# A fused transformer kernel whose stages outside the attention work by token halves

### What is the reference?

```python
x = x + xattn0(layernorm(x), itok, ctx_2048, ctx_2048, ctx_2048)   # routed by token id
x = x + ffn0(layernorm(x), gate_cp, up_cp, down_cp)
x = x + xattn1(layernorm(x), ctx_2048, Wq, bq, Wkv, bkv, Wp, bp)
x = x + ffn1(layernorm(x), sw1, swg, sw2, rw1, rwg, rw2, Wg, Wdown, Wup, biases)

# xattn0: 4 experts of 256 hidden units, expert = token id // 3125
g = silu(h @ Wg[e].T); u = h @ Wu[e].T; out = where(expert_ids == e, (g * u) @ Wd[e].T, out)
# ffn0: 256 -> 1024 -> 256; the three weights are cubic splines through control points
down_w(silu(gate_w(h)) * up_w(h))
# xattn1: 16 heads of 16; q, k, v and the probabilities quantised to 8 bits
attn = softmax(q @ k.T); out = fq_unsigned(attn) @ v @ Wp + bp
# ffn1: shared expert plus the 8 best of 16 experts (latent 64, hidden 128)
shared = (x @ sw1.T * relu(x @ swg.T)**2) @ sw2.T
p = top-8 of sigmoid(x @ Wg.T) + biases, normalised * 2.5
acc = sum_e w[:, e] * ((xl @ rw1[e].T * relu(xl @ rwg[e].T)**2) @ rw2[e].T)   # xl = x @ Wdown.T
out = shared + acc @ Wup.T
```

### What was edited?

Norm, residual and moments become items of their own for each half. In the routed layer and in the feed-forward layer the blocks go half by half: first the eight hidden blocks of half 0, then those of half 1 (`part(j)`). The residual add, moments, scales and transposes of half 0 for the next norm are placed behind given blocks of half 1, and so are queries 0 and 1 and the quantisation of half 0's queries. Half 1's follow after the last block, in the first of the two layers between the key and value items. Behind the attention, norm, router, latent projection and top-8 choice are done per half, one after the other. The 32 expert steps go through all 16 experts for half 0 and then for half 1; the router's weights are broadcast in 32 loads of 256 KB into eight buffers (before: 16 of 512 KB into four), and half 0's output is computed between half 1's expert steps. The attention's buffers `pu` and `pT` and the query weights move to other addresses, and the query weights are loaded behind the routed layer (before: behind the feed-forward layer).

```diff
...
-NW = 4
+NW = 8
...
 def schedule():
-    order = [("norm", 0, n) for n in range(4)]
+    order = []
+    for h in range(2):
+        order += [("scale", 0, h), ("norm", 0, 2 * h), ("norm", 0, 2 * h + 1)]
     order += [("z", j) for j in range(3)] + [("spline", 0)]
+    behind = {7: [("resid", 1, 0)], 8: [("moments", 1, 0)], 9: [("scale", 1, 0)], 11: [("norm", 1, 0)], 12: [("norm", 1, 1)],
+              23: [("resid", 2, 0)], 24: [("moments", 2, 0)], 25: [("scale", 2, 0)], 26: [("norm", 2, 0)], 27: [("norm", 2, 1)],
+              28: [("vturn", 0), ("vturn", 1), ("query", 0)], 29: [("query", 1)], 30: [("quant", 0)]}
     for j in range(16):
         if j + 3 < 16:
             order.append(("z", j + 3))
         order.append(("y", j))
         if 1 + j < 12:
             order.append(("spline", 1 + j))
-    order += [("key", n) for n in range(4)] + [("value", 0), ("value", 1)]
-    order += [("norm", 1, n) for n in range(4)] + [("value", 2), ("value", 3), ("gu", 16)]
+        order += behind.get(j, [])
+    order += [("resid", 1, 1)] + [("key", n) for n in range(4)] + [("moments", 1, 1), ("value", 0), ("value", 1), ("scale", 1, 1)]
+    order += [("value", 2), ("value", 3), ("norm", 1, 2), ("norm", 1, 3), ("gu", 16)]
     for j in range(16, 32):
         if j + 1 < 32:
             order.append(("gu", j + 1))
         order.append(("y", j))
-        if j == 29:
-            order += [("vturn", 0), ("vturn", 1)]
-    order += [("norm", 2, n) for n in range(4)] + [("query", n) for n in range(4)]
+        order += behind.get(j, [])
+    order += [("resid", 2, 1), ("moments", 2, 1), ("scale", 2, 1), ("norm", 2, 2), ("norm", 2, 3), ("query", 2), ("query", 3)]
     order += [("oturn", n) for n in range(4)] + [("proj", n) for n in range(4)]
-    order += [("norm", 3, n) for n in range(4)]
-    order += [("router", 0), ("latent", 0), ("latent", 1), ("gu", 32), ("wturn", 0), ("wturn", 1), ("gu", 33)]
+    order += [("norm", 3, 0), ("norm", 3, 1), ("router", 0), ("latent", 0)]
+    order += [("norm", 3, 2), ("norm", 3, 3), ("router", 1), ("latent", 1)]
+    order += [("gu", 32), ("wturn", 0), ("gu", 33), ("wturn", 1)]
     return order
...
+def part(j):
+    return j % 16 // 8, j % 8
...
+            def rows_out(h):
+                sp.wait_ge(S["drained"], drained(FIRST[("wturn", h)]))
+                sp.dma_start(half(wrow, h), half(wT[:, :], h)).then_inc(S["wrow_out"], 16)
+            rows_out(0)
             sp.wait_ge(S["wrow_out"], 16)
-            for e in range(NE):
-                if e >= NW:
-                    sp.wait_ge(S["scaled"], 2 * (e - NW + 1))
-                sp.dma_start(wb[e % NW][:, :], wrow[e:e + 1, :].broadcast_to((P, T))).then_inc(S[f"wb_in{e % NW}"], 16)
+            for k in range(HALVES):
+                h, w = k // NE, k % NW
+                if k == NW:
+                    rows_out(1)
+                if k == NE:
+                    sp.wait_ge(S["wrow_out"], 32)
+                if k >= NW:
+                    sp.wait_ge(S["scaled"], k - NW + 1)
+                sp.dma_start(wb[w][:, :], half(wrow[k % NE:k % NE + 1, :], h).broadcast_to((P, HALF))).then_inc(S[f"wb_in{w}"], 16)
...
-            pool.wait_ge(S["q_ready"], 1)
             for q in range(2):
+                pool.wait_ge(S["q_ready"], q + 1)
                 queries(0, q)
             scales(0, 0)
...
-            def root(layer):
-                act.wait_ge(S["variance"], 2 * layer + 2)
-                if layer == 0:
+            def root(layer, h):
+                act.wait_ge(S["variance"], 2 * layer + h + 1)
+                if layer + h == 0:
                     act.wait_ge(S["zeroed"], 1)
-                act.activation(std[:, :], mv[:, :, 1], ACT.Sqrt, bias=eps[:, :]).then_inc(S["std_ready"], 1)
-            def normalise_rest(layer):
-                act.wait_ge(S["scales_ready"], layer + 1)
-                for t in range(4, NT):
+                t = slice(4 * h, 4 * h + 4)
+                act.activation(std[:, t], mv[:, t, 1], ACT.Sqrt, bias=eps[:, :]).then_inc(S["std_ready"], 1)
+            def normalise_rest(layer, h):
+                act.wait_ge(S["scales_ready"], 2 * layer + h + 1)
+                for t in (4 * h + 2, 4 * h + 3):
                     act.activation(xn[:, t, :], X[:, t, :], ACT.Identity, scale=rstd[:, t:t + 1],
                                    bias=shift[:, t:t + 1]).then_inc(S["norm_rest"], 1)
...
+                if kind == "scale":
+                    root(*entry[1:])
+                    normalise_rest(*entry[1:])
+                    if entry[1:] == (0, 1):
+                        act.wait_ge(S["ctx_in"], 16)
+                        copy(ch[:, :, :], craw[:, :, :], "ctx_high")
+                elif kind == "norm":
                     norm_highs(entry)
-                    if q == 3 and layer == 0:
+                    if entry[1:] == (0, 3):
                         late_constants()
                         controls(0)
                 elif kind in ("z", "gu"):
...
+            def scale(layer, h):
+                t = slice(4 * h, 4 * h + 4)
+                dve.wait_ge(S["std_ready"], 2 * layer + h + 1)
+                own.link(dve.reciprocal(rstd[:, t], std[:, t]))
+                dve.scalar_tensor_tensor(shift[:, t], mv[:, t, 0], -1.0, rstd[:, t],
                                          ALU.mult, ALU.mult).then_inc(S["scales_ready"], 1)
-                for t in range(4):
+                for t in (4 * h, 4 * h + 1):
                     dve.tensor_scalar(xn[:, t, :], X[:, t, :], mv[:, t, 0:1], rstd[:, t:t + 1],
                                       ALU.subtract, ALU.mult).then_inc(S["norm_ready"], 1)
...
-                dve.wait_ge(S["summed"], 16 * layer + 15 + h)
+                dve.wait_ge(S["summed"], 16 * (layer - 1) + 8 * (h + 1))
                 for b in (2 * h, 2 * h + 1):
                     o = X[:, 2 * b:2 * b + 2, :].rearrange("p t d -> p (t d)")
                     ins = dve.tensor_tensor(o, o, bank[4 + b], ALU.add)
-                    own.mark(ins) if b < 3 else ins.then_inc(S["residual"], 1)
-                own.wait()
-                if h:
-                    dve.wait_ge(S["residual"], layer + 1)
...
+            def quantise(h, groups):
+                t = slice(4 * h, 4 * h + 4)
+                qg = qraw[:, t, :].rearrange("p t (h d) -> p t h d", d=HD)
+                own.wait()
+                own.link(dve.tensor_scalar(qs[:, t, 0:HEADS], qmax[:, t, :], 0.25 / 127.0, 1e-8, ALU.mult, ALU.max))
+                own.mark(dve.tensor_scalar(nqs[:, t, 0:HEADS], qs[:, t, 0:HEADS], -1.0, None, ALU.mult))
+                own.link(dve.reciprocal(qrs[:, t, :], qs[:, t, 0:HEADS]))
+                own.link(dve.tensor_scalar(qrs[:, t, :], qrs[:, t, :], 0.25, None, ALU.mult))
+                for a, b in groups:
+                    own.link(dve.tensor_tensor(qg[:, :, a:b, :], qg[:, :, a:b, :],
+                                               qrs[:, t, a:b].unsqueeze(3).broadcast_to((P, NT // 2, b - a, HD)), ALU.mult))
+                    dve.tensor_scalar(qint[:, t, a * HD:b * HD], qraw[:, t, a * HD:b * HD], MAGIC, -MAGIC,
+                                      ALU.add, ALU.add).then_inc(S["q_ready"], 1)
...
+            add_projection(0)
+            moments(0)
+            add_projection(1)
+            scale(3, 0)
+            moments(1)
+            for q in range(2):
+                norm_lows(("norm", 3, q))
+            scale(3, 1)
+            logits(0)
+            latent_lows(0)
+            for q in (2, 3):
+                norm_lows(("norm", 3, q))
+            choose(0)
+            logits(1)
+            latent_lows(1)
+            shared_product(0)
+            weights_out(0)
+            choose(1)
+            shared_product(1)
+            weights_out(1)
...
+            def final(q):
+                if q % 2:
+                    pe.wait_ge(S["res_ready"], q)
+                pe.wait_ge(S["acc_low"], q // 2 + 1)
+                pe.wait_ge(S["low_ready"], 18)
+                o = [bank[4 + q // 2][:, t * D:(t + 1) * D] for t in range(2)]
                 for t in range(2):
-                    mm3(bank[q][:, t * D:(t + 1) * D], both(sh_h, sh_l, ALL, cols((2 * q + t) * P)),
-                        both(s2h, s2l, ALL), t == 0, False, group=False)
+                    mm3(o[t], both(sh_h, sh_l, ALL, cols((2 * q + t) * P)), both(s2h, s2l, ALL), t == 0, False, group=False)
+                for t in range(2):
+                    mm = mm3(o[t], both(ah, al, ALL, cols((2 * q + t) * P)), both(wuh, wul, ALL), False, True, group=False)
+                mm.then_inc(S["final"], 1)
...
                 pe.wait_ge(S["scaled"], k + 1)
-                pe.matmul(bank[4 + k % 2], e2[:, k // 2, :, :].rearrange("p a b -> p (a b)"), hp[k % 4],
-                          start=k < 2, stop=k >= HALVES - 2, skip_group_check=True).then_inc(S["expert_sum"], 1)
-            pe.wait_ge(S["acc_low"], 2)
-            for q in range(4):
```

(156 more changed lines are left out.)

233 lines of the change are left out of this document (102 added, 131 removed).

### What did one profiled run look like?

The page is one execution under the profiler, slowest core; times in us unless marked ns, Lnnn a source line. Parts: engine busy times, 40 slices in busy tenths (PEclk is TensorE's granted clock), DMA queues, the critical chain, the costliest instruction groups (busy, mean ns, idle before and its releaser), DMA issues.

```text
span 501.3 us, 8761 instructions
## 1 busy us (share of the span) xinstructions
PE 405.6 (81%) x2696; PEld 282.4 (56%) x2696; DVE 353.3 (70%) x522; ACT 295.5 (59%) x477; POOL 196.2 (39%) x347
## 2 busy tenths in 40 slices
PE   1779999697999946368878888888888569999995
PEld 1557779686878836134444444444444458666664
DVE  4777765547863378599989999999999266533333
ACT  3534341632222244388988989899889634766640
POOL 1665631304330011763333334434333700387760
PEclk9989999797999989555565555555565577999998
DMA  8710000000000039299999999999999500553402
GB/s 292 320 65 20 1 1 1 1 0 0 1 2 0 1 74 213 39 159 188 181 185 193 189 181 193 187 185 191 185 195 189 85 1 1 200 184 133 160 2 84
DMA packets 148472, 56.18 MB, mean 112 GB/s; under 512 B 137040, under 2 KB 145104, under 8 KB 147808
## 3 DMA queue, kind: packets, MB, share of 16 engines
q1 hardware_dynamic: 148448, 55.87, 50.8%
HBM read 21.19 MB, written 1.11 MB: 45 GB/s over the span
## 4 chain that ended last, share of the span: by engine, by line
PE 47%; DVE 21%; DMA 13%; issue 11%; ACT 5%; POOL 2%; SPq 0%; DVEq 0%; POOLq 0%; ACTq 0%
DMA pT<-pu 11%; DVE smax L1011 8%; PE psum L1128 7%; PE psum L1129 6%; PE psum L1130 6%; PE psum L1415 5%; PE psum L1177 5%; PE psum L1394 3%; PE psum L1395 3%; PE psum L1148 3%; PE psum L1291 3%; ACT pu L725 2%; PE psum L1307 2%; DVE pl L796 2%; DMA toki<-in_tok 2%
## 5 line engine op out<-in xcount | busy, mean ns | idle before, releaser
L725 ACT ACTIVATE pu<-psum,smax,qsh 128x1024 uint16<-128x1024 f32 x128 | 153.4, 1201 | 21.5 <-POOL smax L357 14.6
L1011 DVE TENSOR_REDUCE smax<-psum 128x1 f32<-128x1024 f32 x128 | 153.5, 1219 | 12.8 <-PE psum L1307 10.8
L1307 PE MATMUL psum<-kT,qT 64*128 64x512 bf16 x256 | 76.5, 597 | 27.7 <-ACT pu L725 22.8
L1291 PEld LDWEIGHTS psum<-vint,pT 128*128 128x128 f16 x1024 | 46.8, 105 | 69.9 <-issue 47.3
L1291 PE MATMUL psum<-vint,pT 128*128 (+1 forms) x1024 | 61.3, 178 | 13.2 <-DMA pT<-pu 13.1
L357 POOL TENSOR_SCALAR smax<-smax,nqsh 128x1 f32<-128x1 f32 x120 | 31.8, 265 | 99.5 <-DVE smax L1011 99.3
L596 POOL TENSOR_TENSOR hp<-hp,wb 128x512 f32<-128x512 f32 x32 | 40.8, 1283 | 45.9 <-DMA wb<-router_rows 33.5
L839 DVE TENSOR_TENSOR prod<-gate_s,psum 128x512 f32<-128x512 f32 x34 | 23.3, 684 | 43.0 <-POOL gate_s L472 16.1
L1103 DVE TENSOR_TENSOR hp<-sq,psum 128x512 f32<-128x512 f32 x32 | 22.0, 688 | 31.3 <-PE psum L1415 28.5
L1307 PEld LDWEIGHTS psum<-kT,qT 64*128 64x128 bf16 x256 | 13.5, 101 | 42.5 <-ACT pu L725 31.3
L1148 PE MATMUL psum<-idf,xn 128*128 128x128 f32 x64 | 14.9, 424 | 27.0 <-DVE xn L814 25.5
(11 more groups left out here) (207 smaller groups left out, 898.3 us busy)
## 6 DMA issues: line engine op xcount, KB each, us to landing
wb<-router_rows SPq DMA_DIRECT2D x16, 512.0 KB, 3.7
cps<-in_cpw SPq DMA_DIRECT2D x3, 1024.0 KB, 12.4
X<-in_x SPq DMA_DIRECT2D x2, 512.0 KB, 4.1
craw<-in_ctx_t SPq DMA_DIRECT2D x1, 1024.0 KB, 7.8
tab<-in_table SPq DMA_DIRECT2D x1, 1024.0 KB, 10.5
side<-in_upper SPq DMA_DIRECT2D x1, 1024.0 KB, 14.5
e1raw<-in_rwg_t SPq DMA_DIRECT2D x2, 512.0 KB, 8.1
e1raw<-in_rw_t SPq DMA_DIRECT2D x2, 512.0 KB, 9.0
```

Source lines behind the costliest of these rows:

```text
L725: act.activation(part(pu, n, t), scores[slot(n, t)], ACT.Exp, bias=smax[t % 4][:, 1:2], scale=qsh[n % 3][:, t:t + 1], accum_out=zsum[n % 3 ...
L1011: dve.reduce_max(smax[t % 4][:, 0:1], scores[slot(n, t)], AX.X).then_inc(S["reduced"], 1)
L1291: mm = pe.matmul(mixed[:, t * HD:(t + 1) * HD], p[:, c * P:(c + 1) * P], vint[:, c, bass.ds(h * HD, HD)], start=c == 0, stop=c == NT - 1)
L1307: mm = pe.matmul(scores[slot(n, t)][:, b * HALF:(b + 1) * HALF], qT[n % 3][rows, t * P:(t + 1) * P], kT[n % 3][rows, :], start=True, stop= ...
```

### What were the times without the change?

| | |
|---|---|
| median of 3 runs | 502.78 us (502.09 to 503.25) |
| profiled execution: time, span | 503.07 us, 501.3 us |
| PE / PE weight load busy | 405.6 us (81%) / 282.4 us (56%) |
| DVE / ACT / POOL busy | 353.3 us (70%) / 295.5 us (59%) / 196.2 us (39%) |
| mean granted PE clock | 0.771 |
| chain that ended last | PE 47%, DVE 21%, DMA 13%, issue 11%, ACT 5%, POOL 2% |

### Did it help?

Slower: a run takes 2.6% more time than it did.

The changed kernel takes 515.56 us (median of 4 runs, 515.01 to 516.43) and the kernel before, timed with it, 502.43 us. The ratio is 1.0265 with a 95% interval of 1.0237 to 1.0294: 13.1 us slower, far outside the range of 481 to 496 us.

The account below looks back on a forecast made before the run. Outside the attention TensorE was taken to bound the kernel, running dry between stages. Gains of 6 + 6 + 3 + 2 us less 2.5 us made 14.5 us, so 488.3 us, range 481 to 496.

Parts of the forecast that it names:

- I take off 2 to 3 us: Stages whose TensorE has no slack: inserted DVE and ACT work, with table loads between gates, costs 2 to 3 us.
- about 3 us gained behind the attention: Projection to experts: half 0 starts transposes after its own moments, the router's small operations double; about 3 us gained.
- a gain of 1 us at the start: Start of the kernel: the change gives 1 us there.
- The second norm beside keys and values: Norm 1 in the prediction: half 0 normalised earlier, half 1 behind the keys and values; about 6 us back.
- The third norm up to the attention: Norm 2 to first scores: half the residual adds, moments, transposes and queries leave the path; net about 6 us gained.
- The tail from the first expert sum: End of the kernel: only half 1's last sums remain behind the experts; 1 us gained.
- The attention stayed as it was: Attention, some 190 us: should stay as it is.
- The way to a slower result: Inserted norms, queries and table loads block the four-bank ring: 20 us lost against 17 gained, 506 us; slower 0.03.

Follow-up runs that it names:

- the last run: Changed kernel with half 0's scales, transposes and queries behind the last block, the earlier order behind the attention and the context's early high part: 495.08 us.

### Why was the prediction wrong?

**The main cause.** The change put half 0's next norm and queries beside half 1's blocks, and made the stage behind the attention go half by half; both orders put short work in front of work that TensorE was waiting for, on engines that go in order, and the first also put matmuls into stages where TensorE was full. With half 0's scales, transposes and queries moved behind the last block and all else kept, the kernel took 504.63 us instead of 515.56, so their place costs 10.9 us. With the order behind the attention undone alone it took 506.31 us, 9.2 us less. With both undone and the context's high part made as early as before, it took 495.08 us: these three orders cost 20.5 us, and what is left of the change is 7.1 us faster than the kernel before (502.21 us). What each wait is worth within these numbers is read from single traces.

**The step that failed first: "I take off 2 to 3 us" for the items among full stages.** The direction was seen, TensorE busy 29.73 of 30 us there, and also the table loads between gates, but the price came out at 10.9 us. By the offsets in the traces the two stages with the items grew by 7.3 us and by 5.2 us. Two things were left out. First, the forecast named only the DVE and ACT work and the table loads. It took half 0's transposes and queries off the path between the layers as a gain and put at nothing the TensorE time that they need among full blocks: the feed-forward layer had 32 matmuls more and took 5.2 us longer than without the items (of these, 1.7 us went when the table loads were left out), against 1.5 us saved behind it. Second, the price of the table loads had to be read from the one gate behind them: ScalarE held block 13's gate back by 4.39 us (two table loads of 1.28 us, root, round trip to DVE, two tiles), the product behind it held a bank of the ring, and TensorE stood still 2.48 and 1.31 us and then ran at half clock. With the root replaced by an identity, so that no tables are switched, the kernel took 510.17 us, 5.4 us less: half of this cost is the table loads and what they set off. How the rest of the routed layer's loss, some 4 us, divides between the round trip, the ring and the moved transposes stays open.

**The second: about 3 us gained behind the attention, because "half 0 can start its transposes after its own moments".** The transposes did start a little sooner after the attention (12.6 us behind its output's transposes, before 15.3), and yet the stage grew from 39.4 to 48.2 us. The forecast followed half 0 and not half 1. Half 1's root stood on ScalarE behind half 0's latent and came 8.6 us after its moments; and TensorE, idle again and again between its short bursts, went at half clock through both routers and latents. Moving the root alone shortened the stage by 4.2 us in its trace (2.7 us of the time, within the spread of the runs); undoing the whole order, by 10.4 us in its trace and 9.2 us of the time. So the late root is not all of it; which of the other reordered steps cost the rest was not tried singly.

**The third: a gain of 1 us at the start.** The first sums of the routed layer came 3.4 us later. ScalarE's high part of the context moved behind half 1's norm (14.7 us, before 9.6), and POOL's low part and the first gate wait for it. With it put back alone they came 2.4 us sooner and the kernel took 514.23 us, 1.3 us less, which is hardly clear of the spread. The line was in the diff, as a copy that changed its place in the list.

**Where it was right.** The second norm beside keys and values: forecast about 6 us, from the end of the sums to the key statistics 5.7 us (24.6 to 18.9). The third norm up to the attention: forecast about 6 us net, measured 4.3 (28.9 to 24.6, from the last feed-forward sum to the first row maximum). The tail from the first expert sum: forecast 1 us, measured 1.2. The attention stayed as it was, 187.4 us against 187.9. But with half 0 moved behind the last block the first of these gains stays whole (18.7 us) and of the second 2.8 us of 4.3 (26.1 us). So they come mostly from half 1's shorter chain, and only 1.5 us from the overlap that the forecast named.

**The way to a slower result** was named as TensorE waiting some 2 us at each of about ten insertions. It waited 2.48 and 1.31 us in the routed layer and 1.56 us in the feed-forward layer, 5.4 us in all and not 20; the rest was low clock and moved work, and the stages at the start and behind the attention, which this way to a slower result did not name, lost more. So the kernel became slower only in part by this way. The chance of 0.03 given to a slower kernel was far too small, as the forecast had no row for what stands behind each inserted item on its engine.

The Trainium skill (Perfetto Trace Analysis, "Optimization Strategy") states that a kernel whose busiest engine changes over time may gain by interleaving such regimes. Read as it stands, that speaks for this change. The runs agree only where the neighbour has slack: with half 0's norm and queries in the idle time of half 1's norm the kernel gained, beside full blocks they cost 10.9 us.

### What carries over to other kernels?

Before work is put beside a full stage, look at what stands next in line on each in-order engine: the price of an insertion is the delay of that next item and of the bank it holds, with table loads and waits in it, not the busy time. Matmuls that are moved beside a full stage cost their whole time there, and give back only what the gap they left gets shorter. First try the cheap half of such a change, only the chain of the last half made shorter and the first half's work in that chain's own idle time; here that kept all of the gain at the second norm and two thirds of that at the third, and lost nothing in the full stages. When a stage is cut in halves, follow the second half: its first small step must not queue behind the first half's last large one.

### What was not expected of the hardware?

In these traces the low clock cost about as much as the idle time around it: behind the attention, half by half, 177 matmuls took 38.29 us of busy time at a mean granted clock of 0.72 with 9.9 us idle, and in the order of before 33.15 us at 0.86 with 4.9 us idle. The clock part differs between traces of one order: the last run has the same order and idle time as the second of these and took 36.90 us at 0.77. And a table load of 1.28 us is free where ScalarE waits anyway: in the run with half 0's scales behind the last block it stands at 80.83 us, ahead of a 6.3 us wait, and holds nothing up.
